# Moving the dequantisation of a down-projection matrix from the opening block into the first feed-forward tile

**Trace summary.** How to read it: one execution, slowest core, us unless ns; L and a number is a source line. 1 busy time by engine, 2 the same in 40 slices (tenths; PEclk the granted TensorE clock), 3 DMA queues, 4 the chain that set the end, 5 groups by cost and what they waited for, 6 DMA issues and landing times. The chain is left out here.

```text
span 1729.3 us, 24540 instructions
## 1 busy us (share of the span) xinstructions
PE 1606.0 (93%) x8186; PEld 745.6 (43%) x8268; DVE 1052.0 (61%) x1434; ACT 809.5 (47%) x1443; POOL 184.2 (11%) x198
## 2 busy tenths in 40 slices
PE   2998999999879999999999999999976599999998
PEld 1665565565413333333333333333234356555555
DVE  6564445443578888888888888888639422223212
ACT  2552222323137777777777777777741112121111
POOL 3122211202100002210000000000017200000000
PEclk9999999999869999999999999999989699999999
DMA  4221112122101101111111011110126201010000
GB/s 127 63 71 57 44 41 81 49 67 71 46 1 27 33 17 51 52 33 45 34 28 30 22 29 32 32 32 24 32 80 199 92 1 63 10 35 38 24 25 25
DMA packets 84391, 80.51 MB, mean 47 GB/s; under 512 B 31648, under 2 KB 62560, under 8 KB 83936
## 3 DMA queue, kind: packets, MB, share of 16 engines
q1 hardware_dynamic: 84320, 79.57, 15.1%
HBM read 51.35 MB, written 27.79 MB: 46 GB/s over the span
## 5 line engine op out<-in xcount | busy, mean ns | idle before, releaser
L1419 DVE TENSOR_REDUCE at_negmax<-at_max 128x1 f32<-128x1024 f32 x512 | 608.9, 1215 | 123.9 <-PE at_max L1627 118.8
L1553 ACT ACTIVATE at_prob<-at_s 128x512 f32<-128x512 f32 x990 | 538.4, 597 | 196.9 <-PE at_s L1658 179.4
L1658 PE MATMUL at_s<-deq 128*128 128x512 bf16 x910 | 289.6, 385 | 9.7 <-ACT at_prob L1553 4.3
L1627 PE MATMUL at_max<-deq 96*128 96x512 bf16 x1024 | 277.8, 391 | 16.7 <-DVE at_negmax L1419 10.9
L1668 PE MATMUL at_o<-at_prob,vst 128*32 128x512 f32 x2048 | 273.6, 606 | 6.6 <-issue 2.4
L1658 PEld LDWEIGHTS at_s<-deq 128*128 128x128 bf16 x990 | 81.8, 97 | 307.6 <-ACT at_prob L1553 275.2
L509 DVE SCALAR_TENSOR_TENSOR ffn_h<-ffn_up,up_scale,ffn_sil 128x512 f32<-128x512 f32 (+1 forms) x44 | 33.0, 751 | 227.4 <-ACT ffn_sil L546 227.4
L1627 PEld LDWEIGHTS at_max<-deq 96*128 96x128 bf16 x1024 | 97.4, 98 | 149.3 <-DVE at_negmax L1419 50.9
L1126 PE MATMUL f_up<-f_xT_hi,up_hi 128*128 128x512 f16 (+1 forms) x352 | 134.1, 381 | 4.7 <-DVE f_h L913 4.7
L578 PE MATMUL ffn_up<-ffn_xT_hi,up_hi 128*128 128x512 f16 (+1 forms) x352 | 134.8, 383 | 1.4 <-DVE ffn_xT_lo L499 1.4
L546 ACT ACTIVATE ffn_sil<-ffn_up,up_scale 128x512 f32<-128x512 f32 (+1 forms) x44 | 30.3, 688 | 225.9 <-PE ffn_up L578 225.9
(11 more groups left out here) (208 smaller groups left out, 1800.8 us busy)
## 6 DMA issues: line engine op xcount, KB each, us to landing
deq<-qparts SPq DMA_DIRECT2D x192, 64.0 KB, 2.2
qparts<-f_parts SPq DMA_DIRECT2D x12, 384.0 KB, 2.6
xin<-in_x SPq DMA_DIRECT2D x4, 1024.0 KB, 7.2
xres<-in_x SPq DMA_DIRECT2D x4, 1024.0 KB, 5.3
x<-xres SPq DMA_DIRECT2D x4, 1024.0 KB, 4.7
attn_out<-at_out SPq DMA_DIRECT2D x16, 256.0 KB, 2.6
op_res<-x SPq DMA_DIRECT2D x16, 256.0 KB, 2.8
x<-op_res SPq DMA_DIRECT2D x16, 256.0 KB, 2.0
```

The source lines that it names most:

```text
L1419: nc.vector.tensor_reduce(negmax[half][:, col:col + 1], max_bank[j % 2][:, :], AX.X, ALU.max, negate=True).then_inc(max_read, 1)
L1553: nc.scalar.activation(prob[n % 2][:, h, :], bank_of(s, wide), ACT.Exp).then_inc(exp_done, 1)
L1627: last = nc.tensor.matmul(max_bank[j % 2][:, half * TT:(half + 1) * TT], qst[i][0:SROWS, t // SUB, h, t % SUB * P:(t % SUB + 1) * P], kst[ ...
L1658: nc.tensor.matmul(bank_of(s, wide), kst[i][:, kt * P:(kt + 1) * P], qst[i][:, half, h, :], start=True, stop=True).then_inc(s_ready, 1)
```

**Timings so far.**

| what | value |
|---|---|
| time, median of three (lowest to highest) | 1733.05 us (1730.52 to 1733.72) |
| the profiled execution: time, span | 1731.17 us, 1729.3 us |
| PE busy over the span, mean granted clock | 93%, 0.974 |
| PE busy, 0 to 20, 20 to 35, 35 to 45, 45 to 55 us | 2.20, 2.93, 9.45, 8.85 us |
| PE busy, each stretch of 10 us from 55 to 115 us | 10.00 us |
| DVE busy, 20 to 35, 35 to 45, 45 to 55 us | 12.17, 3.55, 6.96 us |
| POOL, scaling of pieces 0 and 1 (L320) | 17.91 to 22.79 us, 4.88 us |
| ACT, casts of pieces 0 and 1 (L401) | 16.58 and 18.17 us, 1.26 and 1.36 us |
| ACT, splitting of units 0 and 1 (L216), casts of units 2 and 3 (L193) | from 19.44, 1.06 us; from 22.98, 1.14 us |
| first SiLU on ACT, its table load ahead of it | 40.85 us; 38.86 us, 1.28 us |

**Reference program.**

```python
def dequant_q40(w, s, out_features, in_features):
    msb = w >> 4
    lsb = (w & 15 ^ 8) - 8
    g = jnp.concatenate([msb, lsb], axis=1).reshape(-1, GROUP)
    return (g.astype(s.dtype) * s[:, None]).reshape(out_features, in_features)

def _L0_ffn_ref(x, w1, s1, w2, s2, w3, s3):      # dim 512, hidden 1376
    W1 = dequant_q40(w1, s1, hidden, dim)
    W3 = dequant_q40(w3, s3, hidden, dim)
    W2 = dequant_q40(w2, s2, dim, hidden)
    h = jax.nn.silu(x @ W1.T) * (x @ W3.T)
    return h @ W2.T

x = x + 0.5 * _L0_ffn_ref(_layernorm(x), ...)
x = x + _L0_attn_ref(_layernorm(x), ...)         # 32 heads of 16, 8 KV heads, sign-quantised projections
x = x + 0.5 * _L0_ffn_ref(_layernorm(x), ...)
```

**Change tried.** The load of the packed down matrix and of its scales goes behind those of up units 2 and 3 in the opening. Its unpacking, casts and scalings leave the opening. In `ffn_project` DVE does the four unpackings and its two scalings after the low parts of units 2 and 3, ahead of the first tile's chunks; ACT does its two casts after the high parts of those units; POOL does its two scalings ahead of those of units 4 and up. PE waits for the four pieces just before the first `turn2`. The packed array now lives through both blocks, and some work tiles of the projection are laid over it.

```diff
@@ -123,6 +123,7 @@
 WRING = 3
 UNITS_UP = 2 * HC
 FIT_LINKS = 5
+PIECES, ON_POOL = 4, 2
 PR = HID * 4 // (2 * GROUP)
 
 
@@ -158,6 +159,38 @@
         self.par_ready, self.row_ready, self.row_stored, self.row_back, self.o_stored = (sem(n) for n in (
             "par_ready", "row_ready", "row_stored", "row_back", "o_stored"))
         self.row_chain = sem("row_chain")
+        self.packed2, self.gscale2 = sb("packed2", [P, PR, GROUP], I32), sb("gscale2", [P, PR, 2], F32)
+        self.packed2_ready, self.nib2_ready, self.nib2_float, self.deq2_ready = (sem(n) for n in (
+            "packed2_ready", "nib2_ready", "nib2_float", "deq2_ready"))
+        self.deq2 = W["deq2"].rearrange("p (r h c) -> p r h c", h=2, c=GROUP)
+        self.deq2_int = W["deq2"].bitcast(I32).rearrange("p (r h c) -> p r h c", h=2, c=GROUP)
+        self.pieces = [slice(PR * i // PIECES, PR * (i + 1) // PIECES) for i in range(PIECES)]
+
+    def unpack2(self, nc, i):
+
+        r = self.pieces[i]
+        if i == 0:
+            nc.vector.wait_ge(self.packed2_ready, 32)
+        nc.vector.tensor_scalar(self.deq2_int[:, r, 0, :], self.packed2[:, r, :], 4, None, ALU.arith_shift_right)
+        nc.vector.tensor_scalar(self.deq2_int[:, r, 1, :], self.packed2[:, r, :], 28, 28, ALU.arith_shift_left,
+                                ALU.arith_shift_right).then_inc(self.nib2_ready, 1)
+
+    def to_float2(self, nc, i):
+
+        nc.scalar.wait_ge(self.nib2_ready, i + 1)
+        nc.scalar.copy(self.deq2[:, self.pieces[i]], self.deq2_int[:, self.pieces[i]]).then_inc(self.nib2_float, 1)
+
+    def scale2(self, eng, i):
+
+        if i < ON_POOL:
+            eng.wait_ge(self.nib2_float, i + 1)
+        else:
+            eng.wait_ge(self.nib2_ready, i + 1)
+        r, n = self.pieces[i], self.pieces[i].stop - self.pieces[i].start
+        source = self.deq2 if i < ON_POOL else self.deq2_int
+        eng.tensor_tensor(self.deq2[:, r].rearrange("p r h c -> p (r h) c"), source[:, r].rearrange("p r h c -> p (r h) c"),
+                          self.gscale2[:, r].rearrange("p r h -> p (r h)").unsqueeze(2).to_broadcast([P, 2 * n, GROUP]),
+                          ALU.mult).then_inc(self.deq2_ready, 1)
 
     def load(self, sp, u):
 
@@ -297,29 +330,13 @@
         sb = lambda n, s, d: c.enter_context(nc.sbuf_tensor(n, s, d))
         bank = [c.enter_context(nc.psum_tensor(f"prep_bank{i}", [P, TT], F32)) for i in range(2)]
         ident = W["ident"]
-        packed2, gscale2 = sb("packed2", [P, PR, GROUP], I32), sb("gscale2", [P, PR, 2], F32)
         gmax, gfit = sb("gscale_max", [P, 2 * HC], F32), sb("gscale_fit", [P, 2 * HC], F32)
-        deq2 = W["deq2"].rearrange("p (r h c) -> p r h c", h=2, c=GROUP)
-        deq2_int = W["deq2"].bitcast(I32).rearrange("p (r h c) -> p r h c", h=2, c=GROUP)
         xin = W["xin"]
         stats, mv = sb("prep_stats", [P, SUB, 6], F32), sb("prep_mv", [P, SUB, 2], F32)
         ve, rstd, tmp = (sb(f"prep_{n}", [P, SUB], F32) for n in ("ve", "rstd", "tmp"))
         gtail_set, gscale_loaded, gscale_ready = (sem(n) for n in ("gtail_set", "gscale_loaded", "gscale_ready"))
-        packed2_ready, nib2_ready, nib2_float, deq2_ready = (sem(n) for n in (
-            "packed2_ready", "nib2_ready", "nib2_float", "deq2_ready"))
         ident_zero, ident_ready, pool_chain = (sem(n) for n in ("ident_zero", "ident_ready", "prep_pool"))
         x_ready, stats_ready, rstd_ready, xn_ready = (sem(f"prep_{n}") for n in ("x_ready", "stats_ready", "rstd_ready", "xn_ready"))
-        PIECES = 4
-        pieces = [slice(PR * i // PIECES, PR * (i + 1) // PIECES) for i in range(PIECES)]
-        ON_POOL = 2
-
-        def scale_piece(eng, i):
-
-            r, n = pieces[i], pieces[i].stop - pieces[i].start
-            source = deq2 if i < ON_POOL else deq2_int
-            eng.tensor_tensor(deq2[:, r].rearrange("p r h c -> p (r h) c"), source[:, r].rearrange("p r h c -> p (r h) c"),
-                              gscale2[:, r].rearrange("p r h -> p (r h)").unsqueeze(2).to_broadcast([P, 2 * n, GROUP]),
-                              ALU.mult).then_inc(deq2_ready, 1)
 
         block = c.enter_context(nc.Block())
 
@@ -334,11 +351,11 @@
                     sp.dma_start(q.gscale[0:HTAIL, w, HC - 1, :], q.s_view[w][(HC - 1) * P:HID, :]).then_inc(gscale_loaded, 16)
             for u in range(2):
                 q.load(sp, u)
-            sp.dma_start(packed2.rearrange("p r c -> p (r c)"),
-                         io["w2"].rearrange("(p r) c -> p (r c)", p=P)).then_inc(packed2_ready, 16)
-            sp.dma_start(gscale2.rearrange("p r h -> p (r h)"), io["s2"].rearrange("(p g) -> p g", p=P)).then_inc(packed2_ready, 16)
             for u in range(2, RING):
                 q.load(sp, u)
+            sp.dma_start(q.packed2.rearrange("p r c -> p (r c)"),
+                         io["w2"].rearrange("(p r) c -> p (r c)", p=P)).then_inc(q.packed2_ready, 16)
+            sp.dma_start(q.gscale2.rearrange("p r h -> p (r h)"), io["s2"].rearrange("(p g) -> p g", p=P)).then_inc(q.packed2_ready, 16)
 
         @block.gpsimd
         def _(pool):
@@ -353,9 +370,6 @@
             pool.wait_ge(gscale_ready, 1)
             for u in range(2):
                 q.scale(nc, u)
-            for i in range(ON_POOL):
-                pool.wait_ge(nib2_float, i + 1)
-                scale_piece(nc.gpsimd, i)
             for u in range(2, RING):
                 q.scale(nc, u)
 
@@ -377,28 +391,15 @@
             for u in range(2):
                 q.unpack(nc, u)
             normalise_rows(nc, dve, xin, mv, rstd, rstd_ready, 1, xn_ready)
-            dve.wait_ge(packed2_ready, 32)
-            for i, r in enumerate(pieces):
-                nc.vector.tensor_scalar(deq2_int[:, r, 0, :], packed2[:, r, :], 4, None, ALU.arith_shift_right)
-                nc.vector.tensor_scalar(deq2_int[:, r, 1, :], packed2[:, r, :], 28, 28, ALU.arith_shift_left,
-                                        ALU.arith_shift_right).then_inc(nib2_ready, 1)
-                if i == 1:
-                    for u in range(2, RING):
-                        q.unpack(nc, u)
+            for u in range(2, RING):
+                q.unpack(nc, u)
             for u in range(2):
                 q.low_part(nc, u, bank[u])
-            for i in range(ON_POOL, PIECES):
-                dve.wait_ge(nib2_ready, i + 1)
-                scale_piece(nc.vector, i)
-            dve.wait_ge(deq2_ready, PIECES)
 
         @block.scalar
         def _(act):
             for u in range(2):
                 q.to_float(nc, u)
-            for i in range(ON_POOL):
-                act.wait_ge(nib2_ready, i + 1)
-                nc.scalar.copy(deq2[:, pieces[i]], deq2_int[:, pieces[i]]).then_inc(nib2_float, 1)
             for u in range(2):
                 q.high_part(nc, u, bank[u])
             for u in range(2, RING):
@@ -679,16 +680,20 @@
         S = lambda n: sem(f"f1_{n}")
         pb = lambda n: c.enter_context(nc.psum_tensor(f"f1_{n}", [P, TT], F32))
         up_bank, y_bank, x_bank = [pb(f"up{w}") for w in range(2)], [pb(f"y{s}") for s in range(SUB)], [pb(f"x{i}") for i in range(2)]
+        room = q.packed2.rearrange("p r c -> p (r c)").bitcast(F32)
         xin, xres = W["xin"], W["xres"]
         xT_hi, xT_lo = sb("xT_hi", [P, DC, TT], F16), sb("xT_lo", [P, DC, TT], F16)
         sil, h = sb("sil", [P, TT], F32), sb("h", [P, TT], F32)
         h_hi = [sb(f"h_hi{i}", [P, TT], F32R) for i in range(2)]
         h_lo = [sb(f"h_lo{i}", [P, TT], F32R) for i in range(2)]
-        stats, mv = sb("stats", [P, SUB, 6], F32), sb("mv", [P, SUB, 2], F32)
+        FREE_AT = 3 * TT + 3 * TT // 2
+        stats = room[:, FREE_AT:FREE_AT + 6 * SUB].rearrange("p (s n) -> p s n", s=SUB)
+        mv = room[:, FREE_AT + 6 * SUB:FREE_AT + 8 * SUB].rearrange("p (s n) -> p s n", s=SUB)
         ve, rstd, tmp = sb("ve", [P, SUB], F32), sb("rstd", [P, SUB], F32), sb("tmp", [P, SUB], F32)
         zT_hi, zT_lo = sb("zT_hi", [P, DC, TT], F16), sb("zT_lo", [P, DC, TT], F16)
-        raw, fin, neg, rest = (sb(n, [P, TT], F32) for n in ("raw", "fin", "neg", "rest"))
-        parts = sb("parts", [P, 3, TT], BF16)
+        raw, fin, neg = (room[:, i * TT:(i + 1) * TT] for i in range(3))
+        parts = room[:, 3 * TT:3 * TT + 3 * TT // 2].bitcast(BF16).rearrange("p (a t) -> p a t", a=3)
+        rest = sb("rest", [P, TT], F32)
         vt = sb("vt", [P, NKV, SUB, 2 * HD], F32)
 
         xin_ready, xres_ready, out_stored = S("xin_ready"), S("xres_ready"), W["x1_stored"]
@@ -822,6 +827,8 @@
                         third_part(z, u)
 
             pool.sem_inc(part3_done, FREE)
+            for i in range(ON_POOL):
+                q.scale2(nc.gpsimd, i)
             for u in range(RING, UNITS_UP):
                 if u == 2 * RSTD_STEP:
                     rstd_of(1, 0)
@@ -978,6 +985,10 @@
             xT_low(0)
             for w in range(2):
                 q.low_part(nc, 2 + w, x_bank[w])
+            for i in range(PIECES):
```

(6 more changed lines are left out.)

**Effect.** Change in run time: -0.39%.

The changed kernel took 1723.91 us (median of five runs, 1722.0 to 1727.98) against 1730.58 us (1729.42 to 1733.72) for the kernel before in the same series: a ratio of 0.9961, 95% interval 0.9942 to 0.9980, 6.7 us less. Its profiled execution took 1727.98 us, with a span of 1726.1 us.

The account below looks back on a forecast made before the run. The opening was taken as bound by DVE, not PE; -11.2 us at the tile's start plus 5.1 us of wait gave -6.1 us, to 1727.0 us, eight times in ten between 1723.5 and 1731.0.

Parts of the forecast that it names:

- The start of the tile: End of the opening block: without the down matrix work, PE starts the first tile near 20.3 us, 11.2 us earlier.
- The wait put back: First tile, before the first turn2: PE waits about 5.1 us for DVE, and chunk 0's chain moves by as much.
- The unpacking: First tile, on DVE: one piece in 0.8 us and three in 1.6 us each, 5.6 us in the sum.
- the splits ahead of it: First tile: from PE's start to the end of the split of units 2 and 3, 8.1 us.
- DVE's two scalings: First tile, after the unpackings and before the first turn2: DVE scales two pieces in 3.1 us.
- The sum: Whole kernel: -11.2 us at the opening plus 5.1 us of wait gives -6.1 us, to 1727.0 us.
- the strongest way to a slower kernel: First tile: unpackings held behind POOL, some 4 us, and half-clock chunk 1, 5 us; about 1737 us; slower by over 0.2%: 0.04.
- Does a start carry to the end?: From 55 us on PE is full, so an earlier start of the first tile should carry to the end.

**Why the time fell as forecast, and which terms of the sum were off.**

**Main cause.** The kernel became 6.7 us faster (ratio 0.9961, 0.9942 to 0.9980) because DVE's stream in the opening block, which alone kept TensorE from starting the first tile, became shorter by more than the tile took back. In the traces the tile starts 12.0 us earlier (19.46 for 31.47 us) and the first read of the down matrix comes 5.3 us earlier. Part of what fell away was not work: two shifts of 256 values on DVE, 0.28 us each when alone, took 2.33 and 2.63 us because each stood behind a scaling that POOL was running and ended 0.15 us after it. This hold made DVE's stream 4.4 us longer. With all the work left in the opening and only the up units put ahead of the down matrix, which removes that hold, the kernel had a ratio of 0.9970 (0.9954 to 0.9986) and was 3.5 us ahead at the first down matmul, against 5.1 us for the full change. With the work put back in its old order, but the new loads and tiles kept, the ratio was 1.0001 (0.9990 to 1.0013). So the larger part of the gain in the traces is the hold that went. The move itself adds about 1.6 us in them, which the times do not resolve.

**The start of the tile, forecast 11.2 us earlier, came 12.0 earlier.** The mechanism was right: POOL's scaling of two up units ends the shorter block. The term was 0.8 us too small, since ACT was taken to split both units before it casts the next; the first split ran at 14.62 us, while TensorE still turned the second unit, and the casts began at 16.22 instead of near 16.9. The rest is that TensorE started 0.5 us behind the last engine, and not 0.7.

**The wait put back, forecast 5.1 us, was 5.6 us, and the first `turn2` came 18.47 us after the tile's start instead of 16.8.** This is the mis-sized term: the DVE work between the tile's start and that `turn2`. The unpacking was right (5.6 us), and the splits ahead of it took 8.3 us for 8.1. DVE's two scalings were taken at 3.1 us from a stretch in which POOL was idle, and took 4.55. The prediction noted that POOL ends before DVE does, and took that for harmless. What counted was the overlap: DVE began at 33.33 us while POOL's second piece ran to 34.86, and the first scaling took 3011 ns, the second 1611. With POOL's share cut to one piece, done before DVE began, three scalings took 1618 ns each. Counted from the tile's start, `turn2` came 6.7 us later than before the change (18.47 less 11.77), and only 5.6 of them are idle time. Most of the rest is that the up matmuls of chunk 0 came later too: they began 0.24 us later after the tile's start, and their first three starts were 0.43 us apart, where those before the change were 0.22 apart.

**The sum.** The two errors, 0.8 us at the tile's start and 1.7 from there to `turn2`, had opposite signs and in part cancelled: the forecast was 6.1 us, the traces show 5.3 at `turn2` and 5.1 at the first down matmul. The medians differ by 6.7 us, nearer to the forecast than to the traces, but the interval runs from 3.5 to 10.0 us: that the time came out so close is in part luck. The absolute forecast of 1727.0 us was 3.1 us above the median, mostly because the median of the kernel before was itself 2.5 us lower over five runs than over the first three (1730.58 for 1733.05).

**What was named as the strongest way to a slower kernel (about 1737 us) came true in one half.** The later unpackings of the down matrix might have been held behind POOL: they were not, and took 0.88 us each while POOL ran. TensorE might have run chunk 1 at half its clock: the granted clock did fall to 0.50 from about 34.5 to 41.3 us. It cost far less than the 5 us feared: only the first four of the 24 matmuls were slow, and at full speed TensorE would merely have come sooner to its next wait, for the up units that POOL finished at 45.44 us. With TensorE kept busy in the wait the clock stayed at 1.00 and the first down matmul started 0.5 us earlier. The price is not fixed: with one piece on POOL the half clock came 1.3 us later, and the first down matmul started 1.1 us later than with TensorE kept busy.

**Does a start carry to the end?** With the dequantisation left out altogether the first down matmul came 11.4 us and the last feed-forward's first sum 13.8 us ahead of the kernel before, and the time fell by 11.0 us (ratio 0.9937, 0.9920 to 0.9953). It carries, as forecast. Single executions blur it: two traces of one kernel, equal at the first down matmul, are 2.8 us apart at the end. In the changed kernel's own trace the clock, back at full speed, fell again in the attention (0.73 and 0.69 in 500 to 508 us, against 0.75 and 1.00 before), and from the first to the last maximum of the attention 3 us of the lead were lost. That the clock is the cause is a reading of the traces; no run tested it.

The Trainium skill, "SBUF — State Buffer", section "SBUF: two separate sides", says that VectorE and GpSimd share a pair of ports as an exclusive lock for whole instructions. The lock concerns a VectorE instruction in a two-port mode, or one with two SBUF inputs against a GpSimd instruction that reads SBUF. By that rule DVE's first scaling, which reads the integers and the scales from SBUF, starts in earnest when POOL's piece ends, and the traces agree to within 0.15 us: POOL's end at 34.86 plus two scalings at 1.57 us gives 38.0, and they ended at 37.88; in the kernel with all the work in the opening and the up units ahead, POOL's end at 24.02 plus 3.14 gives 27.16, and they ended at 27.04.

**What to carry to other kernels.**

Before work is moved, look for instructions on its engine that take many times their usual length (0.28 us turned into 2.3): the hold may be the larger prize, and a change of order can collect most of it. When a duration is carried from one stretch to another, ask what the other engine runs beside it in the new stretch: here POOL finished first and had still taken 1.4 us from DVE, which finished last. Splitting a two-input job between DVE and POOL is worth only what does not overlap: here POOL's second piece, 2.5 us long, saved DVE nothing.

**What the runs showed of the hardware.**

- A shift over a piece of 640 values has 0.40 us from start to start, one over 704 values 0.80 us, before and after the change, and the latter with POOL idle or not. The pieces are 10 and 11 rows of 64. The Trainium skill, "VectorE: DVE Perf Modes", section "Mode 2×_2P — use both read ports for one tensor", asks for an even outermost non-unit dimension, or equal odd ones in source and destination. That would fit if the dense packed source counts as one run of 704 values and the strided destination as 11 rows; no run here changed the number of rows, so this is argued and not shown. The slow shifts over 704 values were not held by POOL (0.88 us), while two of the fast ones over 256 values were.
- TensorE's granted clock reads 1.00 in the first 20 us and at the tile's start (19 to 26 us after the change, 31 to 38 before it), yet eight transposes there take 1.94 us. That is their length where the clock later reads 0.50 (1.97), and not where it later reads 1.00 (1.04 to 1.09). So a reading of 1.00 does not show full speed this early in a trace; the instruction's own length is the better witness.
